# Gated cross-attention and routed FFN: a shorter head, a masked tile finished in two parts, and two products swapped in two quads

## What was changed

There are 41 warm-up transposes instead of 62. The second token tile is loaded by ScalarE's queue. The inverse square root has nine steps instead of eleven, its second refinement being an ordinary Newton step. In the first batch the inverse square roots of the next norms come behind the low parts of the keys, the two roundings of the output weights behind those of the keys, and the first projection takes all high weights ahead of the low ones. In the first pass gate and up of the masked tile are rounded and split at once; their difference is subtracted behind that and rounded and split later, from a place of its own. The last matmul of a quad waits for the difference, the earlier ones only for gate and up. In the third quad and in the last the seventh product is issued ahead of the fifth.

```diff
-WARM_UP = 62
+WARM_UP = 41
-NORM_STEPS = 4 + 4 * REFINE
+NORM_STEPS = 10
+SEVENTH_FIRST = (2, QUADS - 1)
...
+        a_diff = low("a_diff", [STACK, 2, P], F32)
...
         def _(sp):
-            for t in range(ST):
-                sp.dma_start(xres[:, t, :], x_tiles[:, t, :]).then_inc(s_x0[t], 16)
+            sp.dma_start(xres[:, 0, :], x_tiles[:, 0, :]).then_inc(s_x0[0], 16)
...
         def _(eng):
+            eng.dma_start(xres[:, 1, :], x_tiles[:, 1, :]).then_inc(s_x0[1], 16)
...
                 if part.first:
                     context_keys_hi(b)
                     context_values_hi(b)
-                    for j in range(2):
-                        weight_hi(3, j)
...
                 key_hi(1)
-                if not part.first:
+                if part.first:
+                    for j in range(2):
+                        weight_hi(3, j)
+                else:
                     context_keys_hi(b)
...
-                step(nc.vector.tensor_scalar(bits, v.bitcast(I32), 1, None, ALU.logical_shift_right))
-                step(nc.vector.tensor_scalar(y.bitcast(I32), bits, -1.0, RSQRT_SEED, ALU.mult, ALU.add))
-                for _ in range(REFINE):
-                    step(nc.vector.tensor_tensor(z, y, y, ALU.mult))
-                    step(nc.vector.scalar_tensor_tensor(out=z, in0=z, scalar=CUBIC, in1=v, op0=ALU.mult, op1=ALU.mult))
-                    step(nc.vector.scalar_tensor_tensor(out=w, in0=z, scalar=1.25 / CUBIC, in1=z, op0=ALU.subtract, op1=ALU.mult))
-                    step(nc.vector.scalar_tensor_tensor(out=y, in0=w, scalar=1.875, in1=y, op0=ALU.add, op1=ALU.mult))
+                step(nc.vector.tensor_scalar(y.bitcast(I32), v.bitcast(I32), -0.5, RSQRT_SEED, ALU.mult, ALU.add))
+                step(nc.vector.tensor_tensor(z, y, y, ALU.mult))
+                step(nc.vector.scalar_tensor_tensor(out=z, in0=z, scalar=CUBIC, in1=v, op0=ALU.mult, op1=ALU.mult))
+                step(nc.vector.scalar_tensor_tensor(out=w, in0=z, scalar=1.25 / CUBIC, in1=z, op0=ALU.subtract, op1=ALU.mult))
+                step(nc.vector.scalar_tensor_tensor(out=y, in0=w, scalar=1.875, in1=y, op0=ALU.add, op1=ALU.mult))
+                step(nc.vector.tensor_tensor(z, y, y, ALU.mult))
+                step(nc.vector.scalar_tensor_tensor(out=w, in0=z, scalar=-0.5, in1=v, op0=ALU.mult, op1=ALU.mult))
+                step(nc.vector.scalar_tensor_tensor(out=y, in0=w, scalar=1.5, in1=y, op0=ALU.add, op1=ALU.mult))
...
                     norm_stats(ST, 3 * ST)
-                    keep_moments(ST, 3 * ST)
...
                 key_lo(1)
                 if part.first:
+                    norm_rsqrt(ST, 3 * ST)
+                    keep_moments(ST, 3 * ST)
                     norm_apply(1)
...
+            def a_part(quad, source, entries, scratch, turn):
+                q, j = quad.q, quad.j
+                nc.vector.tensor_copy(a_stack[:, j, entries], source).then_inc(s_a_hi, 1)
+                dve.wait_ge(s_a_hi, 2 * q + turn)
+                nc.vector.tensor_tensor(a_stack[A_LO, j, entries], scratch, f32(a_stack[A_LO, j, entries]),
+                                        ALU.subtract).then_inc(s_a_st, 1)
...
-                nc.vector.tensor_tensor(scratch[:, DIFF], scratch[:, GATE], scratch[:, UP],
-                                        ALU.subtract).then_inc(s_a_diff, 1)
                 if q >= 2:
                     dve.wait_ge(s_m3, q - 1)
                     dve.wait_ge(s_a_out[j], 16 * quad.p)
-                dve.wait_ge(s_a_diff, q + 1)
-                nc.vector.tensor_copy(a_stack[:, j], scratch[:]).then_inc(s_a_hi, 1)
-                dve.wait_ge(s_a_hi, q + 1)
-                nc.vector.tensor_tensor(a_stack[A_LO, j], scratch[A_LO], f32(a_stack[A_LO, j]),
-                                        ALU.subtract).then_inc(s_a_st, 1)
+                dve.wait_ge(s_a_masked, q + 1)
+                a_part(quad, scratch[:], slice(GATE, DIFF), scratch[A_LO], 1)
+                if q >= 2:
+                    dve.wait_ge(s_a_st, 2 * q - 2)
+                nc.vector.tensor_tensor(a_diff[:, quad.set], scratch[:, GATE], scratch[:, UP],
+                                        ALU.subtract).then_inc(s_a_diff, 1)
+
+            def a_difference(quad):
+                dve.wait_ge(s_a_diff, quad.q + 1)
+                a_part(quad, a_diff[:, quad.set], DIFF, a_diff[A_LO, quad.set], 2)
...
+                if quad.first_pass and q > 2:
+                    a_difference(quad)
                 for n in range(early):
                     add_down(below + n)
...
+                        if lands == 0:
+                            pairs = [(w[:, k], xnt_hi[:, k, :]) for w in w_e for k in range(DT)]
...
                 if s == 0:
-                    pe.wait_ge(s_a_st, q + 1)
+                    pe.wait_ge(s_a_st, 2 * q + 1)
...
                 product(psum_c, W_S4, quad, 6, False)
+                if quad.first_pass:
+                    pe.wait_ge(s_a_st, 2 * q + 2)
                 soft_product(psum_c, quad, DIFF, 1).then_inc(s_m3, 1)
...
-                product_5(quad)
-                product_7(quad)
+                if q in SEVENTH_FIRST:
+                    product_7(quad)
+                    product_5(quad)
+                else:
+                    product_5(quad)
+                    product_7(quad)
                 soft_products(quad)
```

More of the change, by code:

```diff
@@ L47 @@
 RSQRT_SEED = float(0x5F3759DF)
-REFINE = 2
 CUBIC = 0.375 ** 0.5
-NORM_STEPS = 4 + 4 * REFINE
+NORM_STEPS = 10
 ROUTE_STEPS = (1, 5, 6)
@@ L165, in layer_program @@
         rstd = always("rstd", [P, NT], F32)
-        seed = always("seed", [P, NT], I32)
+        seed = always("seed", [P, NT], F32)
         scrap = always("scrap", [P, 1], F32)
@@ L283, in layer_program @@
                for i in range(2)]
-        a_tmp = [nc.alloc_sbuf_tensor_at(f"a_tmp{i}", [STACK, 3, P], F32,
+        a_tmp = [nc.alloc_sbuf_tensor_at(f"a_tmp{i}", [STACK, 2, P], F32,
                                          offset=at_scores + i * width([P, 4, BANK]) + SUM_3 * width([P, BANK]))
@@ L627, in _ @@
                 if quad.first_pass:
-                    sp.wait_ge(s_a_st, q + 1)
+                    sp.wait_ge(s_a_st, 2 * q + 2)
                     sp.dma_start(a_dram[q], f32(a_stack[:, j]).rearrange("p m r -> p (m r)")).then_inc(s_a_out[j], 16)
@@ L1126, in rsqrt_of_variance @@
             def rsqrt_of_variance(step, variance, y, width):
-                v, z, bits = var_eps[:, 0:width], newton[:, 0:width], seed[:, 0:width]
-                w = bits.bitcast(F32)
+                v, z, w = var_eps[:, 0:width], newton[:, 0:width], seed[:, 0:width]
                 step(nc.vector.tensor_scalar(v, variance, EPS, None, ALU.add))
-                step(nc.vector.tensor_scalar(bits, v.bitcast(I32), 1, None, ALU.logical_shift_right))
-                step(nc.vector.tensor_scalar(y.bitcast(I32), bits, -1.0, RSQRT_SEED, ALU.mult, ALU.add))
-                for _ in range(REFINE):
-                    step(nc.vector.tensor_tensor(z, y, y, ALU.mult))
-                    step(nc.vector.scalar_tensor_tensor(out=z, in0=z, scalar=CUBIC, in1=v, op0=ALU.mult, op1=ALU.mult))
-                    step(nc.vector.scalar_tensor_tensor(out=w, in0=z, scalar=1.25 / CUBIC, in1=z, op0=ALU.subtract, op1=ALU.mult))
-                    step(nc.vector.scalar_tensor_tensor(out=y, in0=w, scalar=1.875, in1=y, op0=ALU.add, op1=ALU.mult))
+                step(nc.vector.tensor_scalar(y.bitcast(I32), v.bitcast(I32), -0.5, RSQRT_SEED, ALU.mult, ALU.add))
[6 more added lines that the diff above has]
+                step(nc.vector.scalar_tensor_tensor(out=y, in0=w, scalar=1.5, in1=y, op0=ALU.add, op1=ALU.mult))
             def norm_stats(t0, t1):
@@ L1148, in norm_stats, with norm_rsqrt @@
                 step(last)
+            def norm_rsqrt(t0, t1):
                 rsqrt_of_variance(step, mv[:, t0:t1, 1], rstd[:, t0:t1], t1 - t0)
@@ L1409, in iteration @@
                     norm_stats(3 * ST, NT)
+                    norm_rsqrt(3 * ST, NT)
                     dve.wait_ge(s_moment_t, 1)
@@ L1430, in _ @@
             norm_stats(0, ST)
+            norm_rsqrt(0, ST)
             norm_apply(0)
@@ L1454, in a_tile @@
                     dve.wait_ge(s_at_lo, 2)
-                nc.vector.tensor_tensor(scratch[:, 0:2], bank[BANKS[quad.set][2]][:, 0:2 * P].rearrange("p (m r) -> p m r", m=2),
+                nc.vector.tensor_tensor(scratch[:], bank[BANKS[quad.set][2]][:, 0:2 * P].rearrange("p (m r) -> p m r", m=2),
                                         columns, ALU.mult).then_inc(s_a_masked, 1)
-                dve.wait_ge(s_a_masked, q + 1)
-                nc.vector.tensor_tensor(scratch[:, DIFF], scratch[:, GATE], scratch[:, UP],
-                                        ALU.subtract).then_inc(s_a_diff, 1)
                 if q >= 2:
@@ L1517, in _ @@
                         a_tile(quad)
+                        if q == 0:
+                            a_difference(quad)
```

(17 more changed lines are left out.)

## The computation

```python
def attention(x, ctx):                       # the mask is all False and is not read
    q = einsum('bsd,ed->bse', x, wq)
    k = concat([ctx, einsum('bsd,ed->bse', x, wk)], axis=1)
    v = concat([ctx, einsum('bsd,ed->bse', x, wv)], axis=1)
    attn = softmax(einsum('bqd,bkd->bqk', q, k) / sqrt(512))
    return einsum('bqd,ed->bqe', einsum('bqk,bkd->bqd', attn, v), wo)

def ffn(x):                                  # x: 2048 x 512
    scores = softmax(x @ gate_w.T)           # 64 experts
    w_e = scores, kept at the top 8 of each token, 0 elsewhere
    flat = w_e[:, inv_map]                   # N x 8 groups x 8
    scalar = flat.sum(-1)
    soft = softmax(where(flat == 0, -1e9, flat))
    xg = x[:, None, :] + einsum('ngi,ghi->ngh', soft, mask_up_w)
    g = einsum('ngh,gih->ngi', xg, gate_proj_w)
    u = einsum('ngh,gih->ngi', xg, up_proj_w)
    d = einsum('ngi,ghi->ngh', silu(g) * u, down_proj_w)
    return einsum('ng,ngh->nh', scalar, d)

x = x + tanh(g_xattn) * attention(layernorm(x), ctx)
out = x + tanh(g_ffn) * ffn(layernorm(x))
```

## The kernel as it stood

| | |
|---|---|
| time, median of 3 runs | 1050.77 us (1050.33 to 1052.12) |
| the profiled execution's own time | 1049.79 us |
| its span | 1048.0 us |
| TensorE matmul busy | 1039.9 us (99%) |
| VectorE busy | 753.6 us (72%) |
| GpSimd busy | 621.9 us (59%) |
| ScalarE busy | 391.1 us (37%) |
| granted TensorE clock | 1.0 |

### One profiled run, no edit

One profiled execution on the slowest core, in us unless ns is written; L12 is line 12 of the kernel. 1 busy time (PEld: TensorE's weight loads), 2 busy tenths in 40 slices (PEclk: granted clock), 3 DMA queues, 4 the chain that ended last, 5 costly groups with the idle time before them and its releaser, 6 DMA issues.

```text
span 1048.0 us, 14551 instructions
## 1 busy us (share of the span) xinstructions
PE 1039.9 (99%) x5382; PEld 888.4 (85%) x5382; DVE 753.6 (72%) x1331; ACT 391.1 (37%) x653; POOL 621.9 (59%) x547
## 2 busy tenths in 40 slices
PE   9999999999999999999999999999999999999998
PEld 9889988998988788888888878888888888888887
DVE  7875766687578798788789998766666566566565
ACT  5334324444434434243344424233333333333331
POOL 3012102223335987678789978768777777767661
PEclk9999999999999999999999999999999999999999
DMA  9233324457886305114232543692221120221202
GB/s 331 84 102 101 91 81 112 132 161 152 271 262 215 106 29 75 68 58 65 67 103 91 92 134 119 224 268 98 94 76 57 68 76 28 76 76 48 76 28 81
DMA packets 117431, 117.21 MB, mean 112 GB/s; under 512 B 21297, under 2 KB 98673, under 8 KB 117361
## 3 DMA queue, kind: packets, MB, share of 16 engines
q1 hardware_dynamic: 116928, 116.12, 38.0%
q10 hardware_dynamic: 432, 0.17, 0.1%
HBM read 84.58 MB, written 31.69 MB: 111 GB/s over the span
## 4 chain that ended last, share of the span: by engine, by line
PE 91%; DMA 2%; DVE 2%; POOL 1%; SPq 1%; ACT 1%; issue 0%; DVEq 0%; POOLq 0%; ACTq 0%
PE bank L1836 39%; PE bank L85 36%; PE bank L1639 7%; PE bank L1842 4%; PE bank L1850 2%; DMA x2l<-ot_lo 1%; POOL sums_lo L744 1%; DMA token_sums_l<-sums_lo 1%; PE bank L1658 1%; PE bank L1821 1%; SPq L497 1%; PE bank L1715 1%; DVE a_stack L1466 0%; SPq L491 0%; ACT probs L954 0%
## 5 line engine op out<-in xcount | busy, mean ns | idle before, releaser
L1836 PE MATMUL bank<-x2t,wgu_hi 128*128 128x512 f32 x1144 | 353.0, 390 | 0.0
L718 POOL TENSOR_TENSOR wgu_lo<-wgu_raw,wgu_hi 128x768 fp32r<-128x768 f32 (+2 forms) x143 | 221.3, 1555 | 83.2 <-ACT wgu_hi L881 80.8
L1836 PEld LDWEIGHTS bank<-x2t,wgu_hi 128*128 128x128 f32 x1144 | 214.8, 188 | 44.4
L1836 PE MATMUL bank<-x2t,wgu_lo 128*128 128x512 f32 x572 | 224.1, 392 | 0.8 <-DVE tmp L1533 0.8
L881 ACT CAST wgu_hi<-wgu_raw 128x512 fp32r<-128x512 f32 (+1 forms) x129 | 93.6, 727 | 222.2 <-PE bank L1842 185.4
L1482 DVE TENSOR_TENSOR xres<-xres,bank 128x512 f32<-128x512 f32 x175 | 119.8, 684 | 46.8 <-PE bank L85 46.0
L85 PE MATMUL bank<-wd_hi,at_second 128*128 128x512 f32 x336 | 130.7, 389 | 0.0
L1836 PEld LDWEIGHTS bank<-x2t,wgu_lo 128*128 128x128 f32 x572 | 107.5, 188 | 23.6 <-issue 1.6
L690 POOL TENSOR_TENSOR kt_lo<-ctxt_raw,kt_hi 128x256 fp32r<-128x256 f32 x32 | 24.6, 800 | 132.2 <-ACT kt_hi L889 132.2
L85 PE MATMUL bank<-wd_hi,at_first 128*128 128x512 f32 x256 | 99.8, 390 | 0.3 <-DVE xres L1482 0.3
L1475 DVE TENSOR_TENSOR tmp<-tmp,scalars 128x512 f32<-128x512 f32 x88 | 88.5, 1005 | 3.5 <-DMA scalars<-scals 0.6
(11 more groups left out here) (232 smaller groups left out, 2267.3 us busy)
## 6 DMA issues: line engine op xcount, KB each, us to landing
wgu_raw<-in_w_gate_up SPq DMA_DIRECT2D x43, 512.0 KB, 4.1
wd_raw<-in_w_down SPq DMA_DIRECT2D x22, 512.0 KB, 5.1
a_stacks<-a_stack SPq DMA_DIRECT2D x22, 192.0 KB, 1.9
a_stack<-a_stacks SPq DMA_DIRECT2D x22, 192.0 KB, 4.0
ctxt_raw<-in_ctx_t SPq DMA_DIRECT2D x8, 512.0 KB, 11.6
ctx_raw<-in_ctx SPq DMA_DIRECT2D x8, 512.0 KB, 7.6
x<-x_raw SPq DMA_DIRECT2D x8, 512.0 KB, 8.4
sums_raw<-x SPq DMA_DIRECT2D x16, 256.0 KB, 3.7
```

Of the source, the lines that this page charges most:

```text
L718: last = nc.gpsimd.tensor_tensor(wgu_lo[:, part], raw_of(quad)[:, part], f32(wgu_hi[:, part]), ALU.subtract)
L1836: last = nc.tensor.matmul(out_bank[:], stationary, moving, start=begins and n == 0, stop=n == len(pairs) - 1, skip_group_check=True)
```

## On the chip

Change in run time: +1.3%.

The changed kernel takes 1066.36 us, the median of four runs (1056.44 to 1068.61), against 1050.55 us for the kernel before in the same runs: a ratio of 1.0132, 95% interval 1.0067 to 1.0197. It is slower by 15.8 us. Three of the four runs took 1065.8 to 1068.6 us at a mean granted clock of 0.995 to 0.997; the fourth took 1056.44 us at 1.0. The profiled execution took 1068.61 us, with a span of 1066.8 us against 1048.0 us before.

What follows compares the result with a forecast made beforehand. TensorE, busy for 99% of the span, was taken to bound the kernel. Head 2.3, first scores 0.8, masked tile 1.3 and two quads 0.8, less a 0.4 stall, save 4.8 us: 1046.0 us, range 1044.6 to 1047.8.

Steps and rivals of the forecast that it cites:

- The shorter head: Start of TensorE's stream: dropping the last 21 warm-up transposes saves 2.3 us, less up to 0.4 us stall in the first projection.
- Moving the inverse root behind the keys: Before the first scores: the keys' low part no longer runs behind the next norms' inverse root, saving 0.8 us.
- Finishing gate and up first: Masked tile: rounding and low part handle two thirds of the columns ahead of the subtraction; stack ready in time, saving 1.3 us.
- The extra VectorE instructions: Split masked tile: its added instructions fall on a 72% busy VectorE, mostly where it was waiting for TensorE.
- The fifth product between the seventh and the third sum: Two quads: with the fifth product issued before that wait, TensorE's two waits on the third sum vanish, saving 0.8 us.
- The way to the slower side: Later difference holds back VectorE in 19 quads, 0.2 us each: +3.8 us; with a load-held head 1051.5 us; slower 0.03.

## Afterwards

### Why the prediction was wrong

The change was forecast to save 4.8 us (1046.0 us); it cost 15.8 us (1066.36 against 1050.55 us). Two causes, of about equal size, were measured by themselves. **The split of the masked tile costs 9 us:** with the old head and the split tile, and the two products swapped, the kernel took 1059.18 us against 1050.22 us before. **A pause of TensorE behind a slow store costs about 7 us:** the changed kernel with the store of the token scalars held back took 1058.88 us, 7.5 us less, and with the masked tile in one piece the same hold brought 1055.74 to 1048.83 us, 6.9 us less. With both undone and the rest of the change kept it took 1048.83 us.

- *The shorter head saves 2.3 us, less a new stall of up to 0.4 us.* The term was too high: 1.2 us came from the transposes. The price of 0.109 us each was right for those left out, but the transposes at the start take 0.21 us each, and this stretch lasted until 6.88 us where it had ended at 4.55 us before. Where it ends differs between runs more than the change is worth (4.4 to 7.6 us in the traces with the short head), so the size of this gain is in part luck. No stall came in the first projection; TensorE waited 0.2 us later, at 34.43 us. In the two traces where the slow stretch ended at 4.4 us TensorE waited 0.6 us for the normalized tokens, so there the loads and VectorE set the end of the head.
- *Moving the inverse root behind the keys saves the wait of 0.8 us before the first scores.* Right: it is gone, and with it the stream ran 1.6 us ahead at 38 us.
- *Finishing gate and up first removes the one wait of 1.3 us on the stack.* The wait fell to 0.2 us, but this is where the forecast failed. The low part and the rounding were priced by columns ("two thirds of the columns"). The shortest times follow the columns: the low part took at least 547, 415 and 281 ns for 384, 256 and 128 columns. The averages beside GpSimd do not: 1219, 1197 and 1443 ns. In 19 of 20 quads the smallest of them ended 0.14 to 0.15 us after a GpSimd instruction that was under way, as the one from 535.99 to 537.84 us, with GpSimd's ending at 537.70 us. Its two inputs both lie in SBUF; the casts, with one input, were held in the same way (999 ns on average, 0.22 us at best). So an extra instruction of these kinds can cost as much as a GpSimd instruction, 0.7 to 1.9 us here, and the masked tile's instructions rose from 57.0 to 111.1 us in the first pass.
- *The extra VectorE instructions fall on an engine that is 72% busy, mostly where it was waiting.* This step failed outright. 72% is the share of the whole span; from 330 to 690 us VectorE was busy for 303 of 360 us, with 57 us free, and the split used 37 of them. It then ran late, and TensorE waited eight times for VectorE's product with the group mask (3.2 us in all) and twice for the third sum (3.2 us). In the changed kernel with the scalars' store held back, leaving out only the subtraction on 32 x 128 brought the time from 1058.88 to 1046.40 us.
- *The fifth product between the seventh and the third sum removes 0.8 us in two quads.* The wait in the last quad is gone. In the third quad it grew from 0.4 to 1.8 us, and one of 1.4 us stands 15 us ahead of it, as VectorE came later; with the tile in one piece no wait on the third sum was left. So the swap does what was said, where VectorE has time.
- *The way to the slower side: the later difference holds back VectorE, 0.2 us in each of 19 quads, 3.8 us in all.* The engine, the stage and the instructions were right, and less than half of the size. The late place was not at fault: with the difference finished at once, at the old place, and the store held back, the kernel took 1067.80 us, 9 us more than with the late place, about 3.4 us of it by a lower granted clock after two of the waits. The added instructions are what hurts. With no gain from the head the terms make 1051.7 us, not 1051.5. Any slower outcome was given a chance of 3%.
- *Not seen at all: the pause.* In the attention a store of 512 KB is followed on the same queue by another of 512 KB and one of 8 KB in single floats. In the kernel before the first landed in 5.10 us, just in time (TensorE waited 0.3 us); in the changed kernel in 13.83 us. TensorE idled for 7.9 us and then ran for some microseconds at a granted clock of 0.50. Holding the small store back until the large one had landed cut the wait to 1.6 us. With the old head back and the tile split, the pause came in none of four runs, which lay within 1.1 us of each other. The chain that ended last showed this store in the kernel before, with 5.10 and 8.31 us at two batches; that was the sign that nothing was to spare there.

The Trainium skill, in "SBUF — State Buffer", section "Who interferes with whom", says that a VectorE instruction with two SBUF inputs contends with a GpSimd instruction that reads SBUF, and that the one that comes second is blocked for the other's whole length. The trace agrees: 1.85 us for an instruction that took 0.28 us at best, ending 0.14 us after GpSimd's.

Open: why a head that is 1.6 us shorter brings the pause in most runs. All the work up to 215 us is shifted alike, yet in every trace with the short head the four loads ahead of the store were issued in 2.59 us, where the two with the old head took 3.48 and 3.66 us. Which part of the head does it wasn't tried. The hold is no full cure: with it the store took 6.3 to 7.4 us to land at this batch and TensorE waited 0.9 to 1.8 us behind it. Three of 19 runs of the kernel before, at 1052.1 to 1053.9 us, also show a mean granted clock of 0.998, so that the edge may lie close to it.

### What to carry to other kernels

Price a small VectorE instruction that works in SBUF, a cast as well as one with two inputs, not by its size alone but by the GpSimd instruction that it may meet, and count instructions before splitting one; take the free time of an engine from the stage where the work is added, not from its share of the whole span. Where a store stands on the chain of waits and another store of single floats follows it on the queue, let the small one wait for the large one before moving anything ahead of them.

### What the runs showed of the hardware that was not expected

- A store of 8 KB in single floats took 13.9 us to land (13.5 us in the kernel before), and while it was in flight the rest of the queue crept. The transfers of the changed kernel from 240 to 252 us, in 40 slices (busy tenths, then GB/s), with the packets by size and the small store (KB, us to landing):

```profile
DMA  9999999999896221201010000010000000000109
GB/s 358 381 374 386 376 365 369 285 178 71 34 29 8 7 4 0 4 3 3 0 3 0 3 3 3 3 3 7 3 3 7 3 10 3 3 24 1 0 1 150
DMA packets 3089, 1.04 MB, mean 87 GB/s; under 512 B 2101, under 2 KB 3078, under 8 KB 3089
...
scals<-scal_out SPq DMA_DIRECT2D x1, 8.0 KB, 13.9
```

  Some 2,100 of the 3,089 packets are under 512 B; from 243.6 to 251.7 us no slice but one moved more than 10 GB/s.
- The transposes that open the stream run at two paces: one starts every 0.21 us, and from some moment on every 0.11 us. The moment was 4.55 us in the kernel before, 6.09 us in the run with the old head, and 4.4 to 7.6 us in the six traces with the short head, though TensorE had run without a gap from 1.68 us in all of them. The trace's records of the granted clock begin at this moment, so the 1.00 that a profile prints for the microseconds ahead of it is no measurement; the two paces are one to two, as the two clock levels are. 62 transposes took 8.37 or 9.12 us, 41 took 6.01 to 7.54 us. A saving in their number is uncertain by that much.
